# Attention with a routed feed-forward layer on one core: five of eight chunks of probabilities times values in three fp32r passes, the second norm of six groups on Pool, TensorE's step rearranged

### What does this kernel compute?

```python
# x: 4 x 1024 x 128, float32; 8 experts, hidden width 256
def layer(x):
    n = layernorm(x)
    q, k, v = n @ Wq.T, n @ Wk.T, n @ Wv.T
    score = softmax(einsum('bnd,bmd->bnm', q, k)) / sqrt(128)
    x = x + einsum('bnm,bmv->bnv', score, v)
    n = layernorm(x)
    scores = softmax(n @ w_router + b_router)
    prob, expert = max(scores), argmax(scores)
    y = relu(n @ w1[expert] + b1[expert]) @ w2[expert] + b2[expert]
    return x + y * prob
```

### What was edited?

Five of the eight chunks of groups 0 to 6 (0, 1, 3, 5, 7) are split: ScalarE copies the transposed chunk as a high part in fp32r, VectorE subtracts it from the PSUM tile to get the low part, and TensorE multiplies in three fp32r passes (high by high, low by high, high by low). Pool makes high and low parts of the normalized rows once per group. ScalarE takes chunk 6, which VectorE copied. The second norm of groups 0 to 5 goes from VectorE to Pool. On TensorE the queries, the transposes of the second norm and the router move, so that they stand between a chunk's transpose and its product.

```diff
+    LO_ON_DVE = (0, 1, 3, 5, 7)
+    LO_ON_POOL = ()
...
+        def low_part(eng, p, c):
+            eng.wait_ge(pT_copied[c % 2], T * p + c // 2 + 1)
+            wait(eng, mixed, KC * p + c - 1)
+            eng.tensor_tensor(probsT_lo[:, c % 2, :], ps_t[c % 2][:, :], probsT_hi[:, c % 2, :].bitcast(F32),
+                              ALU.subtract).then_inc(pT_lo[c % 2], 1)
...  # Pool
+            def split_values(k):
+                pool.wait_ge(xn_ready, T * k + T)
+                wait(pool, mixed, KC * 2 * (k // 2 - 1))
+                apart(pool)
+                hi, lo = (values_hl[:, k // 2 % 2, n, k % 2 * T:k % 2 * T + T, :] for n in range(2))
+                pool.tensor_copy(hi, xn[:, k % 2, :, :]).then_inc(split_hi, 1)
+                pool.wait_ge(split_hi, k + 1)
+                pool.tensor_tensor(lo, xn[:, k % 2, :, :], hi.bitcast(F32), ALU.subtract).then_inc(split_lo, 1)
...
                 if r is not None:
                     scale_x1(r)
+                    norm2(r)
                 if k is not None:
                     scale_rows(k)
+                if k is not None:
+                    split_values(k)
                 if r is not None:
                     number_rows(r)
                     scatter_rows(r)
...  # VectorE, step
+                low_part(dve, p, 0)
+                low_part(dve, p, 1)
                 row_max(g, 0)
                 weights(p)
                 if r is not None:
                     residual(r)
                     stats2_of(r)
                 row_max(g, 1)
-                if r is not None:
-                    norm2(r)
+                low_part(dve, p, 3)
                 if k is not None:
                     stats1_of(k)
                 if u is not None:
                     q_lo_of(u)
                 row_max(g, 2)
-                evacuate(p, 6)
+                low_part(dve, p, 5)
                 if r is not None:
                     choose(r)
                 row_max(g, 3)
                 if r is not None:
                     probability(r)
+                low_part(dve, p, 7)
+                if r is not None:
                     place_rows(r)
...  # ScalarE, evacuate and step
-                    act.copy(probsT[:, c % 2, :], ps_t[c % 2][:, :]).then_inc(pT_copied[c % 2], 1)
+                    into = (probsT_hi if is_split(p, c) else probsT)[:, c % 2, :]
+                    act.copy(into, ps_t[c % 2][:, :]).then_inc(pT_copied[c % 2], 1)
...
-                evacuate(p, 2, 3, 4)
-                exponentials(g, 1)
+                evacuate(p, 2, 3)
                 if u is not None:
                     q_hi_of(u)
-                evacuate(p, 5)
+                exponentials(g, 1)
+                evacuate(p, 4, 5)
                 if r is not None:
                     xn2T_of(r)
                 exponentials(g, 2)
+                evacuate(p, 6)
                 if k is not None:
                     norm1(k)
+                if r is not None:
+                    exps_of(r)
                 evacuate(p, 7)
                 if r is not None:
-                    exps_of(r)
                     counts_of(r)
...  # TensorE, transposes, mix and step
+                wait(pe, pT_lo[c % 2], splits_upto(p, c) - is_split(p, c))
...
+                if is_split(p, c):
+                    pe.wait_ge(split_hi, p // 2 * 2 + c // T + 1)
+                    pe.wait_ge(split_lo, p // 2 * 2 + c // T + 1)
+                    pe.wait_ge(pT_lo[c % 2], splits_upto(p, c))
+                    for n, (vh, ph) in enumerate(HI_LO):
+                        last = pe.matmul(ps_u[:, :], values_hl[:, p // 2 % 2, vh, c, :],
+                                         (probsT_hi, probsT_lo)[ph][:, c % 2, :],
+                                         start=(c == 0 and n == 0), stop=(c == KC - 1 and n == 2))
...
                 transposes(p, 3)
-                mix(p, 2)
-                transposes(p, 4)
-                mix(p, 3)
                 if u is not None:
                     if r is not None:
                         pe.wait_ge(x1_ready, T * r + T)
                     queries(u)
+                mix(p, 2)
+                transposes(p, 4)
+                mix(p, 3)
                 logits(g, 2)
                 transposes(p, 5)
+                if r is not None:
+                    transpose_xn2(r)
                 mix(p, 4)
-                if r is not None:
-                    transpose_xn2(r)
                 transposes(p, 6)
-                mix(p, 5)
                 if r is not None:
                     router(r)
                 logits(g, 3)
+                mix(p, 5)
                 transposes(p, 7)
```

More of the change, by code:

```diff
@@ L84, in build_layer @@
         probsT = sb("probsT", [P, 2, G])
+        probsT_hi = sb("probsT_hi", [P, 2, G], F32R)
+        probsT_lo = sb("probsT_lo", [P, 2, G], F32R)
+        values_hl = sb("values_hl", [P, 2, 2, KC, D], F32R)
         xn = sb("xn", [P, 2, T, D])
@@ L201, in build_layer @@
         pT_copied = [sem(f"pT_copied{n}") for n in range(2)]
+        pT_lo = [sem(f"pT_lo{n}") for n in range(2)]
+        split_hi = sem("split_hi")
+        split_lo = sem("split_lo")
         mixed = sem("mixed")
@@ L254, in build_layer, with is_split, splits_upto @@
         LAST = GROUPS - 1
+        def is_split(p, c):
+            return p < LAST and (c in LO_ON_DVE or c in LO_ON_POOL)
+        def splits_upto(p, c):
+            return sum(is_split(q, d) for q in range(p + 1) for d in range(c % 2, KC if q < p else c + 1, 2))
         def ps_att(r):
@@ L473, in scatter_outputs, with norm2 @@
                         bounds_check=last_token, oob_is_err=False).then_inc(b_out[a % RING], 16)
+            def split_values(k):
[6 more added lines that the diff above has]
+                pool.tensor_tensor(lo, xn[:, k % 2, :, :], hi.bitcast(F32), ALU.subtract).then_inc(split_lo, 1)
+            def norm2(r):
+                s = r % 2
+                pool.wait_ge(scale2, r + 1)
+                for j in range(T):
+                    pool.tensor_scalar(pay[:, s, j, 0:D], pay[:, s, j, D:2 * D], mv2[:, j, 0:1], rstd2[:, j:j + 1],
+                                       ALU.subtract, ALU.mult).then_inc(xn2_ready, 1)
             def step(i):
                 g, p, r, k, u = parts(i)
+                low = lambda c: c in LO_ON_POOL and p < LAST and low_part(pool, p, c)
+                low(2)
                 if r is not None:
                     scale_x1(r)
+                    norm2(r)
+                low(4)
                 if k is not None:
                     scale_rows(k)
+                low(6)
+                if k is not None:
+                    split_values(k)
                 if r is not None:
@@ L483, in step @@
                     scatter_rows(r)
-            for i in range(GROUPS):
+            scale_rows(2)
+            for k in range(3):
+                split_values(k)
+            for i in range(1, GROUPS):
                 step(i)
@@ L521, in norm_rows @@
                 wait(dve, values_in[s], 16 * (k // 2))
+                wait(dve, split_lo, k - 1)
                 for j in range(T):
@@ L539, in row_max @@
                                   op=ALU.max, negate=True).then_inc(max_ready, 1)
[L541 to L545, removed]
             def weights(p):
@@ L569, in stats2_of @@
                 wait(dve, scale2, r)
+                wait(dve, xn2_ready, T * r)
                 for j in range(T):
@@ L836, in norm1 @@
                 wait(act, values_in[s], 16 * (k // 2))
+                wait(act, split_lo, k - 1)
                 for j in range(T):
@@ L1043, in mix @@
             def mix(p, c):
-                if c % T == 0:
-                    pe.wait_ge(values_in[c // T], 16 * (p // 2 + 1))
                 if c == 0:
@@ L1049, in mix @@
                 pe.wait_ge(pT_copied[c % 2], T * p + c // 2 + 1)
-                pe.matmul(ps_u[:, :], values[:, c, :], probsT[:, c % 2, :],
-                          start=(c == 0), stop=(c == KC - 1)).then_inc(mixed, 1)
+                if is_split(p, c):
[6 more added lines that the diff above has]
+                                         start=(c == 0 and n == 0), stop=(c == KC - 1 and n == 2))
+                else:
+                    pe.wait_ge(values_in[c // T], 16 * (p // 2 + 1))
+                    last = pe.matmul(ps_u[:, :], values[:, c, :], probsT[:, c % 2, :],
+                                     start=(c == 0), stop=(c == KC - 1))
+                last.then_inc(mixed, 1)
             def attend(v):
@@ L1178, in step @@
                     queries(u)
+                mix(p, 2)
+                transposes(p, 4)
+                mix(p, 3)
                 logits(g, 2)
                 transposes(p, 5)
-                mix(p, 4)
                 if r is not None:
                     transpose_xn2(r)
+                mix(p, 4)
                 transposes(p, 6)
-                mix(p, 5)
                 if r is not None:
```

### Where does the old version spend its time?

How to read it: one execution, slowest core, us unless ns; L and a number is a source line. 1 busy time by engine, 2 the same in 40 slices (tenths; PEclk the granted TensorE clock), 3 DMA queues, 4 the chain that set the end, 5 groups by cost and what they waited for, 6 DMA issues and landing times.

```text
span 248.4 us, 4814 instructions
## 1 busy us (share of the span) xinstructions
PE 224.7 (90%) x1358; PEld 170.9 (69%) x1358; DVE 161.9 (65%) x560; ACT 130.8 (53%) x313; POOL 98.8 (40%) x154
## 2 busy tenths in 40 slices
PE   6989999999999999999999999996959688999940
PEld 5867666777677767777767667666659578888830
DVE  2487543956876686696576995864664894477840
ACT  2536576468368458647653554663434440666620
POOL 3850020121630540631520340334285577577770
PEclk9999999999999999999999999999997979999985
DMA  4998000010200210200110226422020485665100
GB/s 120 284 302 196 1 1 3 1 42 32 98 1 0 85 45 0 106 23 4 48 49 33 77 78 162 119 86 67 25 98 32 119 171 161 162 174 150 44 20 0
DMA packets 18681, 20.00 MB, mean 81 GB/s; under 512 B 4653, under 2 KB 15152, under 8 KB 18656
## 3 DMA queue, kind: packets, MB, share of 16 engines
q1 hardware_dynamic: 15392, 12.85, 19.1%
q0 software_dynamic: 2832, 6.46, 7.7%
q10 hardware_dynamic: 432, 0.40, 0.7%
HBM read 10.08 MB, written 7.97 MB: 73 GB/s over the span
## 4 chain that ended last, share of the span: by engine, by line
PE 69%; POOL 9%; DVE 9%; issue 5%; ACT 2%; DMA 1%; ACTq 1%; DVEq 1%; POOLq 1%
PE ps_u L1050 20%; PE ps_s L1030 18%; PE ps_t L1039 10%; POOL out L469 8%; PE ps_s L1110 3%; PE ps_m L1078 3%; PE ps_m L1060 2%; PE ps_m L1012 2%; PE ps_m L1020 2%; PE ps_m L1072 2%; PE ps_s L1120 2%; PE ps_m L1005 1%; PE ps_t L1120 1%; DMA x_all<-in_L_attn_x 1%; DVE neg_max L538 1%
## 5 line engine op out<-in xcount | busy, mean ns | idle before, releaser
L1050 PE MATMUL ps_u<-probsT,values 128*128 128x512 f32 x128 | 65.7, 599 | 0.6 <-ACT probsT L863 0.6
L460 POOL DMA_INDIRECT expert_rows<-pay,position x32 | 32.1, 1003 | 62.1 <-DVE position L628 47.2
L1030 PE MATMUL ps_s<-keysT,qT 128*128 128x512 f32 x192 | 54.2, 419 | 1.2 <-DVE keysT L529 0.6
L863 ACT COPY probsT<-ps_t 128x512 f32<-128x512 f32 x57 | 32.6, 588 | 37.9 <-PE ps_t L1039 37.8
L538 DVE TENSOR_REDUCE neg_max<-ps_s 128x1 f32<-128x1024 f32 x32 | 39.1, 1224 | 15.9 <-PE ps_s L1030 14.6
L469 POOL DMA_INDIRECT out<-block_out,block_in x39 | 38.4, 984 | 21.6 <-DVE block_out L719 12.0
L855 ACT ACTIVATE probs<-ps_s,neg_max 128x1024 f32<-128x1024 f32 x32 | 35.8, 1118 | 20.1 <-DVE neg_max L538 19.9
L1030 PEld LDWEIGHTS ps_s<-keysT,qT 128*128 128x128 f32 x192 | 34.9, 188 | 13.3 <-issue 4.4
L1039 PEld LDWEIGHTS ps_t<-ident,probs 128*128 128x128 f32 x256 | 30.6, 141 | 12.1 <-issue 6.3
L1039 PE MATMUL ps_t<-ident,probs 128*128 128x128 f32 x256 | 37.3, 273 | 0.0
L900 ACT ACTIVATE hiddenT<-ps_s,block_w 128x128 f32<-128x128 f32 x78 | 24.4, 364 | 15.1 <-PE ps_s L1110 15.1
(11 more groups left out here) (131 smaller groups left out, 303.2 us busy)
## 6 DMA issues: line engine op xcount, KB each, us to landing
block_in<-expert_rows SPq DMA_DIRECT2D x39, 129.0 KB, 2.3
values<-xn SPq DMA_DIRECT2D x8, 256.0 KB, 2.3
w_sb<-in_L_ffn_w SPq DMA_DIRECT2D x1, 1024.0 KB, 7.1
w_sb<-in_L_ffn_w SPq DMA_DIRECT2D x2, 512.0 KB, 8.0
expert_rows<-pad_rows SPq DMA_DIRECT2D x5, 129.0 KB
out<-block_out,block_in POOLq DMA_INDIRECT x39, 2.3
x_all<-in_L_attn_x SPq DMA_DIRECT2D x2, 256.0 KB, 3.0
b_rep<-in_L_ffn_b SPq DMA_DIRECT2D x1, 512.0 KB, 5.0
```

The lines of the kernel that those rows point to most:

```text
L460: pool.indirect_dma_start(out=table[:, :], out_offset=bass.IndirectOffsetOnAxis(ap=position[:, s, j:j + 1], axis=0), in_=pay[:, s, j, :], ...
L863: act.copy(probsT[:, c % 2, :], ps_t[c % 2][:, :]).then_inc(pT_copied[c % 2], 1)
L1030: last = pe.matmul(ps_s[j % 2][:, h * G:(h + 1) * G], qT[:, g % 2, qh, j * P:(j + 1) * P], keysT[:, kh, at:at + G], start=(n == 0), stop=( ...
L1050: pe.matmul(ps_u[:, :], values[:, c, :], probsT[:, c % 2, :], start=(c == 0), stop=(c == KC - 1)).then_inc(mixed, 1)
```

### What were the times without the change?

| What | Value |
|---|---|
| median time | 251.74 us (251.45 to 252.64) |
| the profiled execution: its time, its span | 250.58 us, 248.4 us |
| TensorE matmul, weight load busy | 224.7 us, 170.9 us |
| VectorE, ScalarE, Pool busy | 161.9, 130.8, 98.8 us |
| first transposes of two successive steps start | 79.90 us, 99.74 us |
| second norm of a group on VectorE (4 instructions) | 1.12 us |
| VectorE's copy of one chunk, ScalarE's | 0.69 us, 0.59 us |
| mix matmuls in the chain that ended last | 20% of the span |
| first mix matmul; end of the last step's mix | 25.1 us; about 157.8 us |

### What was expected?

The prediction took TensorE to bound the kernel where the change acts. From 251.74 us it subtracted 6.0 us for the passes and added 2.2 us for the last step: 247.9, stated as 248.0 us, between 245.4 and 251.0.

### Did it help?

New time over old: 1.0115, so slower.

The changed kernel took 254.28 us (median of 4 executions, 253.94 to 256.09) against 251.59 us (median of 4); the ratio is 1.0115, 95% interval 1.0058 to 1.0172. The profiled execution took 254.24 us, its span was 252.5 us.

A forecast was written before the change was run, and what follows sets the result against it.

The forecast's parts named there:

- the last step: Step 7: VectorE can subtract the first low part only after ordering the blocks, so TensorE waits; 2.2 us lost.
- the price of the passes: Probabilities times values: three fp32r passes cost 0.69 us against 0.86 for one fp32 chunk; 35 chunks save 6.0 us.
- The low parts: VectorE's added subtractions: 0.69 us each, five a step 3.45 us, leaving VectorE at about 16.2 us, below TensorE.
- Pool has room.: Added work lies on VectorE and Pool; the forecast said Pool could take its share and gave no cost in time.
- Seven steps were counted alike: The saving of 0.17 us a chunk was applied to five chunks in each of seven steps: 35 chunks, 6.0 us.
- The new order of TensorE's step: Work put between a transpose and its product gives the chunks' copies and subtractions time; the new waits should stay hidden.
- The rival named in the forecast: One chunk a step waits 0.59 + 0.69 us: seven cost 9.0 us, about 257 us; slower by over 0.5%: chance 0.10.

### Why was the prediction wrong?

The forecast was 248.0 us, between 245.4 and 251.0; the kernel took 254.28 us, 1.15% more than before.

**The main cause.** Waits that the change itself created took back more than the passes saved. With three small edits that take most of them away (Pool's split of two groups one step later, two chunks of the last step unsplit, Pool and VectorE kept apart in the prologue) the kernel took 249.77 us, 4.5 us less, and stood at 0.9935 of the kernel before (95% interval 0.9886 to 0.9985) in place of 1.0115.

**What was right: the price of the passes.** Three fp32r passes in place of one fp32 matmul were to save 0.17 us a chunk, 0.86 us a step, 6.0 us in all. In the kernel with the three edits the five steps 2 to 6 took 94.61 us against 98.89 before, 0.86 us each on average (0.66 to 1.27). The low parts, VectorE's subtractions, cost 0.68 us where 0.69 was estimated, and in steps 2 to 6 TensorE waited for them only once, for 0.20 us.

**Right in kind, too small: the last step.** A loss of 2.2 us was forecast because VectorE subtracts the first low part only behind the ordering of blocks. TensorE sat 1.99 us there, and 0.27 and 0.20 at two later chunks, for which the forecast had nothing. The step grew from 18.80 to 21.03 us though its passes should have made it 17.94, a loss of 3.1 us.

**The step that failed: "Pool has room."** The forecast gave no reason for it, and the only figure for Pool in its rows is the busy time, 6.9 of 22 us. Busy time says nothing of an engine that works in order and sits in a wait. The split of the normalized rows into high and low parts, new on Pool, waits in every second group for the running step's last product. Pool stood up to 5.9 us in that wait with the sending of the table's rows behind it, and the second norm, now on Pool as well and 3.16 us long in place of 1.12, came 1.40 and 1.32 us late for TensorE in steps 3 and 5. With that split one step later both steps fell from 20.5 and 20.4 to 19.0 us, 2.9 us in all, with the norm as slow as before.

**Seven steps were counted alike; the first is different.** The new order of TensorE's step was to hide each copy and subtraction behind other work. In step 1 no logits stand between the transposes and the first product, so copy and subtraction lie open: TensorE waited 1.15 us for the first low part and 0.31 for the last, and the step got 0.40 us longer in place of 0.86 shorter, a loss of 1.3 us. That is read from the trace; no run took this wait away.

**The prologue was not looked at.** There Pool's subtraction and VectorE's norm ran at the same time, and VectorE's four instructions took 2.38 us in place of 1.11; the prologue grew by 1.34 us. With Pool held back until VectorE was done they took 1.11 us, and the prologue went back to 13.44 us (13.37 before).

**The sum, mended.** 6.0 us saved; lost 3.1 (last step), 2.9 (steps 3 and 5), 1.3 (step 1) and 1.3 (prologue), 8.6 us: 2.6 us slower, against 2.85 us for prologue and steps in the traces. That the medians differ by 2.7 us as well is in part luck: this sum leaves out the tail, which was 1.3 us longer in the trace after, and the two traced executions differ by 3.7 us. The rival named in the forecast, one wait of copy and subtraction in every step, came true in step 1 and, by the ordering, in the last; steps 2, 4 and 6 got shorter.

**What stays open.** The tail behind the steps took 91.94 us in the trace after against 90.64 before. In six of the seven traces of kernels with the split it took 91.8 to 92.0 us, at a mean granted clock of 0.93 or 0.94, and in the seventh 90.57 us at 0.96; the trace before has 0.92. So the clock may account for the spread among them, but the 1.2 us to the kernel before are not explained, and no run isolated them. Nor was a kernel run with the norm back on VectorE. Each edit alone moved the median by less than 0.5 us, where the traces show 1.3 to 2.9 us for what it mends; one of these traces lost 1.51 us again to the lower clock, the rest is not explained. With Pool's late split alone put back into the kernel with three edits, the ratio to the kernel before rose from 0.9935 to 0.9988, some 1.3 us, and the steps in the trace by 3.1 us; the share of each wait is settled in the traces, not in the times.

### What carries over to other kernels?

Work given to an engine that is idle for most of a step goes into an ordered list: ask what its first wait is for, and what stands behind it, before its busy share. A new wait for "the last use of this buffer" ends at the end of a step, so put it behind the engine's urgent work, or a step later, where it is already met. When every step is to save the same, price the first step, the last one and the prologue by themselves: here they lost 5.7 of the 6.0 us that the seven steps were to save.

### What did the runs show of the hardware?

- A VectorE instruction of 0.34 us (128x128 fp32, SBUF to SBUF, two scalars for each row) took 1.45 us where Pool's subtraction of 1.30 us ran at the same time, and 0.34 us where it didn't; VectorE's subtraction and maximum that read PSUM kept their times beside such a subtraction (0.69 and 1.23 us). The Trainium skill, page "SBUF — State Buffer", section "Who interferes with whom", says that such a `tensor_scalar` can use a port pair that VectorE shares with GpSimd, and that the one which comes second is blocked for the other's whole instruction. The trace agrees with the blocking: the slow instruction ended at 20.50 us, 0.07 us behind Pool's subtraction. It does not show the order, since by the recorded starts VectorE's came 0.08 us ahead of it (19.05 against 19.13 us).
- Pool took 0.79 us (0.785 to 0.818 in 24 of them) for the 128x128 norm that VectorE did in 0.34, and for 128x512 0.61 us for a conversion and 1.29 us for a subtraction. The Trainium skill, page "GPSIMD Engine Reference", section "4.1 Engine selection", puts operations with two inputs at about twice VectorE's time and those with one at roughly its rate. The norm, with one tensor and two scalars for each row, took 2.3 times as long here, and the measurement decides.
- Two us of idle TensorE in the same place were followed by the full granted clock (1.00, the 2.4 GHz level) in the trace of the changed kernel, and by means of 0.63 and then 0.87, partly at the 1.2 GHz level, in that of the kernel with Pool's split later, where the step took 1.51 us longer. Two more traces with the same wait kept the full clock. The cost of a wait can so be more than its length.
